# Time mix of an RWKV layer: k*v in PSUM, states x r in place, channel sums four at a time

## The edit

Three things change in time mix. The replicated v goes to a PSUM ring of its own with three banks; VectorE multiplies it by k in place and scans it from there, and a bank is free when its scan is done. GpSimd multiplies the states by r in place, and the ring of state buffers grows from four to eight, each free when its channel sum is done. The channel sums are issued four steps at a time, to the four groups of 32 columns. To make room in PSUM, the shared VectorE and ScalarE rings shrink from three banks to two each, and there is one output bank instead of two. The counts of bank uses (the hunk left out) no longer hold the steps' own.

```diff
@@ -107,15 +107,16 @@
     v_st = sb("v_st", [P, 2, 4, T], BF16)
     bonus = sb("bonus", [P, T])
     att, og, gstd = sb("att", [P, T]), sb("og", [P, T]), sb("gstd", [P, T])
-    states = [sb(f"states{i}", [P, T + 1]) for i in range(4)]
-    kv = [sb(f"kv{i}", [P, T]) for i in range(2)]
-    rs = [sb(f"rs{i}", [P, T]) for i in range(2)]
+    states = [sb(f"states{i}", [P, T + 1]) for i in range(8)]
 
     LAG = 3
-    RING = 3
+    RING, KV = 2, 3
+    KV_SLOT = [0, 1, 2] * 20 + [0, 1, 0, 2]
+    KV_BACK = [next(d for d in range(1, STEPS) if KV_SLOT[i - d] == KV_SLOT[i]) for i in range(STEPS)]
     dve_bank = [ps(f"dve_bank{i}", [P, T]) for i in range(RING)]
     act_bank = [ps(f"act_bank{i}", [P, T]) for i in range(RING)]
-    out_bank = [ps(f"out_bank{i}", [P, T]) for i in range(2)]
+    kv_bank = [ps(f"kv_bank{i}", [P, T]) for i in range(KV)]
+    out_bank = ps("out_bank", [P, T])
 
     loaded, loaded_mix, loaded_late, cleared = (sem(n) for n in ("loaded", "loaded_mix", "loaded_late", "cleared"))
     dve_full, dve_free, act_full, act_free = (sem(n) for n in ("dve_full", "dve_free", "act_full", "act_free"))
@@ -127,6 +128,7 @@
         sem(n) for n in ("v_step", "v_split", "v_out", "v_stacked", "rep_done", "passed"))
     made = {f: sem(f"{f}_done") for f in "kvrwg"}
     exp_done, rku_done, bonus_done = (sem(n) for n in ("exp_done", "rku_done", "bonus_done"))
+    kv_full, kv_made = sem("kv_full"), sem("kv_made")
     init_done, scan_done, rs_done, red_done = (sem(n) for n in ("init_done", "scan_done", "rs_done", "red_done"))
     att_done, gcentred, gsquared, gstd_done, grstd_done, gscaled, gated = (
         sem(n) for n in ("att_done", "gcentred", "gsquared", "gstd_done", "grstd_done", "gscaled", "gated"))
@@ -248,18 +250,20 @@
         def replicate(b, ft, j):
             if j == 0:
                 pe.wait_ge(v_stacked, (b * FT + ft + 1) * 16 + 16)
-            nc.tensor.matmul(dve_take()[:], rep[:, j % 4, :], v_st[:, ft % 2, j // 4, :], start=True, stop=True)\
-                .then_inc(dve_full, 1)
-
-        def reduce(b, ft, j):
+            wait(pe, scan_done, (b * FT + ft) * RS + j - KV_BACK[ft * RS + j] + 1)
+            nc.tensor.matmul(kv_bank[KV_SLOT[ft * RS + j]][:], rep[:, j % 4, :], v_st[:, ft % 2, j // 4, :], start=True, stop=True)\
+                .then_inc(kv_full, 1)
+
+        def reduce(b, ft, q):
 
             n = b * FT + ft
-            if j == 0:
-                pe.wait_ge(att_done, n + 1)
-            pe.wait_ge(rs_done, n * RS + j + 1)
-            c = 32 * (j % 4)
-            nc.tensor.matmul(out_bank[ft % 2][c:c + 32, :], sel[:, j // 4, :], rs[j % 2][:], start=j // 4 == 0,
-                             stop=j // 4 == 3, skip_group_check=True).then_inc(red_done, 1)
+            if q == 0:
+                pe.wait_ge(att_done, n + 2)
+            pe.wait_ge(rs_done, n * RS + 4 * q + 4)
+            for i in range(4):
+                mm = nc.tensor.matmul(out_bank[32 * i:32 * i + 32, :], sel[:, q, :], states[(4 * q + i) % 8][:, 0:T],
+                                      start=q == 0, stop=q == 3, skip_group_check=True)
+            mm.then_inc(red_done, 1)
 
         def extra(name, b, ft):
 
@@ -314,10 +318,10 @@
             for j in range(RS):
                 if j < RS - 1:
                     replicate(b, ft, j + 1)
-                if j >= LAG:
-                    reduce(b, ft, j - LAG)
-                elif not first:
-                    reduce(*before(b, ft), j - LAG + RS)
+                if j >= LAG + 3 and (j - LAG) % 4 == 3:
+                    reduce(b, ft, (j - LAG) // 4)
+                elif j == LAG - 1 and not first:
+                    reduce(*before(b, ft), 3)
                 for name in extras(ft, j, first, last):
                     extra(name, *of(name, b, ft))
                 if j == RS - 1 and not (last and ft == FT - 1):
@@ -351,8 +355,7 @@
         scans(0, 0, first=True)
         assert (n_dve[0], n_act[0]) == (FIRST_DVE, FIRST_ACT)
         batches(body)(pe)
-        for j in range(RS - LAG, RS):
-            reduce(B - 1, FT - 1, j)
+        reduce(B - 1, FT - 1, 3)
         for name in GROUP_NORM:
             extra(name, B - 1, FT - 1)
 
@@ -380,26 +383,28 @@
             n = (b * FT + ft) * RS + j
             if j == 0:
                 dve.wait_ge(made["k"], b * FT + ft + 1)
-            wait(dve, scan_done, n - 1)
-            nc.vector.tensor_tensor(kv[j % 2][:], k[:, ft % 2], full()[:], ALU.mult).then_inc(dve_free, 1)
-
-        def scan(b, ft, j, behind):
+            dve.wait_ge(kv_full, n + 1)
+            bank = kv_bank[KV_SLOT[ft * RS + j]]
+            nc.vector.tensor_tensor(bank[:], k[:, ft % 2], bank[:], ALU.mult).then_inc(kv_made, 1)
+
+        def scan(b, ft, j):
 
             n = (b * FT + ft) * RS + j
             if j == 0:
                 dve.wait_ge(exp_done, b * FT + ft + 1)
-            dve.wait_ge(dve_free, base[0] + n_dve[0] + RING - behind)
+            dve.wait_ge(kv_made, n + 1)
             dve.wait_ge(init_done, n + 1)
-            nc.vector.tensor_tensor_scan(states[j % 4][:, 1:T + 1], w[:, ft % 2], kv[j % 2][:], states[j % 4][:, 0:1],
+            nc.vector.tensor_tensor_scan(states[j % 8][:, 1:T + 1], w[:, ft % 2], kv_bank[KV_SLOT[ft * RS + j]][:],
+                                         states[j % 8][:, 0:1],
                                          ALU.mult, ALU.add).then_inc(scan_done, 1)
 
         def extra(name, b, ft):
             n = b * FT + ft
             if name == "att":
-                dve.wait_ge(red_done, (n + 1) * RS)
+                dve.wait_ge(red_done, (n + 1) * 4)
                 wait(dve, gated, n)
                 dve.wait_ge(bonus_done, n + 1)
-                nc.vector.tensor_tensor(att[:], out_bank[ft % 2][:], bonus[:], ALU.add).then_inc(att_done, 1)
+                nc.vector.tensor_tensor(att[:], out_bank[:], bonus[:], ALU.add).then_inc(att_done, 1)
             if name == "rku":
                 dve.wait_ge(made["k"], n + 1)
                 dve.wait_ge(made["r"], n + 1)
@@ -480,7 +485,7 @@
             for j in range(RS):
                 if j < RS - 1:
                     outer(b, ft, j + 1)
-                scan(b, ft, j, int(j < RS - 1))
+                scan(b, ft, j)
                 for name in extras(ft, j, first, last):
                     extra(name, *of(name, b, ft))
                 if j == RS - 1 and not (last and ft == FT - 1):
@@ -532,10 +537,10 @@
         def first_column(b, ft, j):
 
             n = (b * FT + ft) * RS + j
-            wait(act, rs_done, n - 3)
+            wait(act, red_done, (b * FT + ft) * 4 + (j - 8) // 4 + 1)
             act.wait_ge(loaded_late, LATE)
             i = ft * RS + j
-            nc.scalar.copy(states[j % 4][:, 0:1], state0[:, b, i:i + 1]).then_inc(init_done, 1)
+            nc.scalar.copy(states[j % 8][:, 0:1], state0[:, b, i:i + 1]).then_inc(init_done, 1)
 
         def extra(name, b, ft):
             n = b * FT + ft
@@ -654,8 +659,8 @@
                 if j == 0:
                     pool.wait_ge(made["r"], b * FT + ft + 1)
                 pool.wait_ge(scan_done, n + 1)
-                wait(pool, red_done, n - 1)
-                nc.gpsimd.tensor_tensor(rs[j % 2][:], r[:, ft % 2], states[j % 4][:, 0:T], ALU.mult).then_inc(rs_done, 1)
+                at = states[j % 8][:, 0:T]
+                nc.gpsimd.tensor_tensor(at, at, r[:, ft % 2], ALU.mult).then_inc(rs_done, 1)
                 for name in extras(ft, j - 1, first, last) + extras(ft, j, first, last):
                     if name[:3] == "mix":
                         mix(b + 1, name[3], 0 if name in extras(ft, j, first, last) else 1)
```

More of the change, by code:

```diff
@@ L161, in count @@
         return sum(uses.get(name, 0) for ft in tiles for j in range(RS) for name in extras(ft, j, last=last))
-    FIRST_DVE = sum(DVE_USES.get(n, 0) for j in range(RS) for n in extras(0, j, first=True)) + 1 + RS + sum(
+    FIRST_DVE = sum(DVE_USES.get(n, 0) for j in range(RS) for n in extras(0, j, first=True)) + sum(
         DVE_USES.get(n, 0) for n in FRONT)
@@ L166, in time_mix @@
         ACT_USES.get(n, 0) for n in FRONT)
-    PER_DVE, PER_ACT = STEPS + count(DVE_USES, range(FT)), count(ACT_USES, range(FT))
+    PER_DVE, PER_ACT = count(DVE_USES, range(FT)), count(ACT_USES, range(FT))
     def batches(body):
```

## The computation

```python
w = exp(-exp(time_decay + tanh(x5[:, :, 1] @ decay_w1) @ decay_w2))
r, k, v = (x5[:, :, 3] @ Wr.T), (x5[:, :, 0] @ Wk.T), (x5[:, :, 2] @ Wv.T)     # each as (b, l, H, S)
def step(s, rkvw):
    r_t, k_t, v_t, w_t = rkvw
    a = k_t[:, :, :, None] * v_t[:, :, None, :]
    out = einsum('bhk,bhkd->bhd', r_t, u * a + s)
    return (a + w_t[:, :, :, None] * s, out)
_, outs = scan(step, s0, (r, k, v, w))
# then: group norm of outs by head, times silu gate g, times Wo, added to x
```

## Baseline

| what | us |
|---|---|
| kernel before, median of 3 runs (5244.69 to 5249.55) | 5245.58 |
| profiled execution: span | 5243.6 |
| span from the first to the last channel sum of L1's time mix (1547 to 2480 us) | 933 |
| the same for L3's time mix (4063 to 4995 us) | 932 |
| TensorE busy, whole span | 4545.6 (87%) |
| VectorE busy, whole span | 3437.7 (66%) |
| ScalarE busy, whole span | 1455.5 (28%) |
| GpSimd busy, whole span | 1764.7 (34%) |

### Its profile

How to read it: one execution, slowest core, us unless ns; L and a number is a source line. 1 busy time by engine, 2 the same in 40 slices (tenths; PEclk the granted TensorE clock), 3 DMA queues, 4 the chain that set the end, 5 groups by cost and what they waited for, 6 DMA issues and landing times. The chain is left out here.

```text
span 5243.6 us, 50935 instructions
## 1 busy us (share of the span) xinstructions
PE 4545.6 (87%) x14498; PEld 1603.0 (31%) x14498; DVE 3437.7 (66%) x4134; ACT 1455.5 (28%) x2072; POOL 1764.7 (34%) x1057
## 2 busy tenths in 40 slices
PE   6999988799978888897886998989986898988879
PEld 2333333244422222221332232323322222222224
DVE  5666666111048888888335877778774888888943
ACT  1333233211012121222212544444451222221212
POOL 2566566200034646464010000101001564646511
PEclk8999999899989999999897999999998999999989
DMA  3111111100010000000022131312101000000000
GB/s 118 52 41 47 46 47 31 82 20 28 0 75 19 15 14 15 14 14 14 25 78 37 38 66 36 69 36 57 22 10 72 15 14 22 14 14 14 14 33 24
DMA packets 75668, 184.22 MB, mean 35 GB/s; under 512 B 13328, under 2 KB 46864, under 8 KB 70416
## 3 DMA queue, kind: packets, MB, share of 16 engines
q1 hardware_dynamic: 71376, 156.00, 10.2%
q0 software_dynamic: 4032, 25.17, 1.3%
HBM read 140.76 MB, written 39.85 MB: 34 GB/s over the span
## 5 line engine op out<-in xcount | busy, mean ns | idle before, releaser
L2118 DVE TENSOR_REDUCE gq_mx<-gq_dve_bank 128x1 f32<-128x512 f32 x1024 | 639.8, 685 | 157.5 <-PE gq_dve_bank L1918 150.6
L2273 ACT ACTIVATE gq_probs<-gq_score 128x1024 f32<-128x1024 f32 x512 | 497.8, 1023 | 547.8 <-PE gq_score L1936 536.8
L658 POOL TENSOR_TENSOR L1tm_rs<-L1tm_r,L1tm_states 128x512 f32<-128x512 f32 x256 | 389.2, 1526 | 408.4 <-PE L1tm_out_bank L261 212.2
L658 POOL TENSOR_TENSOR L3tm_rs<-L3tm_r,L3tm_states 128x512 f32<-128x512 f32 x256 | 388.5, 1523 | 408.7 <-PE L3tm_out_bank L261 213.3
L1434 POOL TENSOR_TENSOR at_total<-at_total,at_probs 128x1024 f32<-128x1024 f32 x192 | 449.6, 2376 | 75.6 <-ACT at_probs L1394 75.6
L1394 ACT ACTIVATE at_probs<-at_score 128x1024 f32<-128x1024 f32 x256 | 251.0, 1023 | 595.7 <-PE at_score L1106 547.6
L1918 PE MATMUL gq_dve_bank<-gq_k_st,gq_q_st 96*128 96x512 bf16 x1024 | 364.9, 395 | 51.4 <-DMA gq_q_st<-q_parts 26.2
L393 DVE TENSOR_TENSOR_SCAN L1tm_states<-L1tm_w,L1tm_states,L1tm_kv 128x512 f32<-128x512 f32 x256 | 389.0, 1520 | 5.5 <-ACT L1tm_states L538 4.2
L393 DVE TENSOR_TENSOR_SCAN L3tm_states<-L3tm_w,L3tm_states,L3tm_kv 128x512 f32<-128x512 f32 x256 | 388.9, 1520 | 5.5 <-ACT L3tm_states L538 4.2
L1275 DVE TENSOR_REDUCE at_mx<-at_dve_bank 128x1 f32<-128x512 f32 x512 | 317.1, 685 | 53.1 <-PE at_dve_bank L1089 51.1
L1936 PE MATMUL gq_score<-gq_q_st,gq_k_st 99*128 99x512 bf16 x1024 | 312.9, 388 | 37.0 <-DMA gq_q_st<-gq_m_part 19.7
(11 more groups left out here) (355 smaller groups left out, 7017.6 us busy)
## 6 DMA issues: line engine op xcount, KB each, us to landing
at_k_st<-k_parts SPq DMA_DIRECT2D x48, 256.0 KB, 4.4
gq_q_st<-q_parts SPq DMA_DIRECT2D x96, 128.0 KB, 4.9
at_ctxT<-context SPq DMA_DIRECT2D x4, 2048.0 KB, 7.2
k_parts<-at_k_part SPq DMA_DIRECT2D x16, 512.0 KB, 2.6
ml_mask_b<-L_mask SPq DMA_DIRECT2D x4, 2048.0 KB, 7.2
L1tm_v_st<-v_parts SPq DMA_DIRECT2D x16, 512.0 KB, 3.4
gq_ctxT<-context POOLq DMA_DIRECT2D x4, 2048.0 KB, 11.3
gq_mask<-L_mask POOLq DMA_DIRECT2D x16, 512.0 KB, 8.9
```

What stands on the lines that cost most here:

```text
L658: nc.gpsimd.tensor_tensor(rs[j % 2][:], r[:, ft % 2], states[j % 4][:, 0:T], ALU.mult).then_inc(rs_done, 1)
L2118: nc.vector.tensor_reduce(mx[:, h, qt, half:half + 1], full(base)[:], AX_X, ALU.max).then_inc(dve_free, 1)
L2273: nc.scalar.activation(probs[i % 4][:], score[unit][:], ACT.Exp).then_inc(score_free, 1)
```

## A guess before measuring

With TensorE relieved of some 210 us per time-mix stage, VectorE was to be the limit; 51 us of scan plus 35 us of idle time made 86 us a stage, about 170 us for both: 5245.6 to 5075 us, 8 in 10 between 4980 and 5180.

## Measured

The edit saved 3.7% of the run time.

The changed kernel takes 5051.39 us (median of 4 runs, 5044.21 to 5056.75) beside 5247.4 us for the kernel before on the same chip: a ratio of 0.963, 95% interval 0.9616 to 0.9644, or 3.7% faster. The profiled execution spans 5042.3 us, 201.3 us less than before.

A forecast was written before the change was run, and what follows sets the result against it.

The forecast's parts named there:

- The way to a slower kernel: Time-mix stages: k*v and scan 0.2 us slower each, 30 us more waits per stage, 5440 us; slower had chance 0.07.
- the shorter lead: Time mix: TensorE replicates v only about two scan steps, 4 us, ahead, so VectorE still waits behind long products.
- The sum: Both time-mix stages: 51 + 35 = 86 us a stage, about 170 us for both, 5245.6 to 5075 us.
- the 51: VectorE's scan in time mix: 256 x 0.2 = 51 us less a stage if most of the GpSimd collision ends.
- the 35: VectorE's idle time in a time-mix stage: only 35 of its 140 us taken away.
- the two gains: Per time-mix stage: 51 us from VectorE's faster scan and 35 us from its shorter idle time.

## Afterwards

### Why the prediction was right, and where its terms were off

The main cause of the measured 3.7% is that VectorE's scan no longer stands still while GpSimd works. Before, the scan read both its inputs from SBUF; now it reads k*v from PSUM. With k*v put back into SBUF (the product then waits for the first column too, which cost one wait of 8.6 us in a stage), the kernel took 5233.24 us, within 0.2% of the kernel before; with GpSimd's product with r cut short besides, it took 5061.54 us. Cutting that product short with k*v in PSUM brought only 0.8% (5010.47 beside 5051.39 us), so what held the scan was GpSimd at work, and not SBUF by itself. The channel sums in four column groups are the smaller part: with one sum a step put back alone the kernel took 5122.47 us, 1.4 points of the 3.7 (at most, as single sums also wait 24.5 us a stage for the one output bank, which no run separates), and that gain hardly exists by itself, as with the scan slow the four-fold sums brought 0.34 points.

The Trainium skill says in "SBUF — State Buffer", section "Who interferes with whom", that a VectorE instruction with two SBUF inputs contends with a GpSimd instruction that reads SBUF, that one with at most one SBUF input does not, and that the loser is held for the whole of the other's instruction. The traces agree: with k*v in SBUF, all 128 scans of the first stage that began beside a GpSimd instruction with over 0.2 us left ended 1.06 to 1.11 us after it, however long it was, and with k*v in PSUM no scan of that stage was over 1282 ns.

Point by point:

- The prediction said that a batch of four sums costs what one does, and that TensorE's 279.6 us of sums a stage become about 70. Right, a little high of its figure: 77.4 us, a batch 1.07 us. The Trainium skill gives up to four times for outputs of at most 32 columns ("TensorEngine Tiling (Array Packing)", section "Theoretical Speedup"); here it is 3.62 against 1.07 us for the same eight matmuls, 3.4 times.
- It said that VectorE, not TensorE, then sets the stage, so that 210 us of TensorE's time buy little. Right: 196 us of TensorE's busy time went, and with one sum a step put back, 168 us of it returned and the stage grew by only 46 us, while the scan kept 1270 ns.
- It said that the scan comes to about 1.32 us, from 1.52, as its collision with GpSimd ends: 51 us a stage. The mechanism was right and the term too small: 1270 ns, 64 us a stage, with no collision left. All of VectorE's busy time fell by 79.6 us a stage (3437.7 to 3278.6 us over the kernel, halved). The durations of its instructions, added up, fell by 69: the scan's 64; 8 of other instructions with two SBUF inputs, the token shift (3086 to 2282 ns each for 4), the scaling of the normed output (906 to 727 ns each for 16) and its gating (27.5 to 25.3 us a stage); less some 4 by which the bonus product, k*v and the mixes grew. The last 10.5 us are a term that the prediction didn't have: instructions overlap more. Before, k*v waited on a semaphore for the scan right ahead of it and, where nothing else held it, started 0.03 us or more after its end (77 of 78 such pairs in the first stage); now it starts 0.07 to 0.09 us before it (77 of 80). The three variants with one sum a step, with k*v in SBUF and with both lack that wait as well and show the same; no run puts the wait back alone.
- It said that k*v stays at 678 ns when written to PSUM. Right: 683. The way to a slower kernel, 0.2 us more for each of the two instructions, did not come about.
- It said that the shorter lead of the replicated v eats into the gain, leaving 35 us a stage off VectorE's idle time. Idle time fell by less, 19 us in the first stage (140.3 to 121.6). Before k*v VectorE idled 90.8 us where it was 123.6, so that the freed TensorE did give back 33 us, while VectorE's waits for the mixes, which take four banks in a row from a ring that is now of two, grew from 5.6 to 20.8 us.
- The sum was 86 us a stage, 5075 us; measured were 100.6 us a stage of the span (201.3 halved) and 5051.39 us, inside 4980 to 5180. The two misses were of opposite sign, so that the total lies nearer than its terms by some luck: the scan and its like gave some 29 us a stage more than the 51, the waits some 14 less than the 35 (201.3 / 2 - 79.6 = 21).
- The prediction priced the two gains as one sum and didn't ask what each is worth alone. The runs show that this matters: undone one by one they cost 1.38 and 3.51 points, undone together 3.85.

### What to carry to other kernels

Where VectorE and GpSimd run side by side, look at the spread of one VectorE instruction, not only its mean: a minimum of 1181 and a maximum of 2355 ns of the same shape was a collision here, and moving one of two SBUF inputs to PSUM ended it at a cost of 5 ns in the instruction that writes it. Before pricing the freeing of a full engine, ask which other engine becomes the limit: some 150 to 170 us of TensorE's time were worth 46 us of the stage with the fast scan (874 to 828) and 14 with the slow one (933 to 919). The matmuls with 32 output columns belonged in different column groups, back to back: a batch of four in one group (5171.99 us) was worse than one sum a step (5122.47 us).

### What the hardware showed that I had not expected

- The block between GpSimd and a scan with two SBUF inputs is total, as far as these traces go: the scan's end came 1.08 to 1.09 us after the end of GpSimd's instruction, whether that lasted 1.99, 2.79 or 2.37 us. I had expected a partial slowdown and left 50 ns of it in the scan.
- Freeing GpSimd made the collision worse: with one sum a step and k*v in SBUF, GpSimd waited for no channel sum and no longer came second to a scan, and the scan's mean rose from 1520 to 1681 ns. The kernel as a whole was 0.15% slower than before.
- The block works both ways, and who starts first decides it. In the kernel before, 34 products with r of the first stage, seen singly, began while a scan ran; all 34 ended 1.05 to 1.07 us after that scan. So GpSimd gained as well: with k*v in PSUM its product with r fell from 1526 to 1302 ns and the longest of it from 2287 to 1693 ns.
